# Attention with relative positions: pairs spelled out, w's low parts on another engine, reciprocals and maximum tiles at other steps

**Profile.** One profiled execution on the slowest core, in us unless ns is written; L12 is line 12 of the kernel. 1 busy time (PEld: TensorE's weight loads), 2 busy tenths in 40 slices (PEclk: granted clock), 3 DMA queues, 4 the chain that ended last, 5 costly groups with the idle time before them and its releaser, 6 DMA issues. The chain is left out here.

```text
span 4159.6 us, 54531 instructions
## 1 busy us (share of the span) xinstructions
PE 3902.9 (94%) x17552; PEld 2571.1 (62%) x17552; DVE 1749.0 (42%) x2511; ACT 1848.7 (44%) x1902; POOL 1875.6 (45%) x778
## 2 busy tenths in 40 slices
PE   6999999999987999899999899999999899988999
PEld 5889898898973444454444444444444444446887
DVE  5222213212114555455455455455455455543332
ACT  3212112121125666566566666566566566641111
POOL 1000000000004777688687777677777777770000
PEclk9999999999987999999999999999999999998999
DMA  5333423424347777777777777677677777725554
GB/s 200 129 120 121 146 105 133 145 91 146 106 119 170 161 165 168 162 159 168 160 160 167 153 165 163 147 164 164 150 163 163 155 165 164 158 72 194 192 190 156
DMA packets 522587, 632.09 MB, mean 152 GB/s; under 512 B 291772, under 2 KB 344380, under 8 KB 516600
## 3 DMA queue, kind: packets, MB, share of 16 engines
q1 hardware_dynamic: 500928, 603.39, 56.0%
q10 hardware_dynamic: 21432, 25.81, 2.3%
HBM read 362.48 MB, written 277.59 MB: 154 GB/s over the span
## 5 line engine op out<-in xcount | busy, mean ns | idle before, releaser
L706 POOL TENSOR_TENSOR prob_sum<-prob_sum,prob 128x1024 f32<-128x1024 f32 x576 | 1360.3, 2385 | 381.2 <-ACT prob L800 381.1
L854 DVE TENSOR_REDUCE half_max<-aux 128x1 f32<-128x512 f32 x1504 | 1014.1, 688 | 756.2 <-PE aux L985 753.0
L800 ACT ACTIVATE prob<-ps_s 128x1024 f32<-128x1024 f32 x768 | 776.4, 1025 | 815.1 <-PE ps_s L1023 786.7
L1037 PE MATMUL ps_o<-prob,v 128*64 128x512 f32 x3072 | 761.2, 614 | 17.4 <-issue 17.4
L985 PE MATMUL aux<-shared 128*128 128x512 f32 x1504 | 656.9, 450 | 117.8 <-DVE half_max L854 75.6
L671 POOL MEMSET offs<- 128x128 f32 x1 | 0.2, 205 | 1197.8 <-POOLq L67 1197.8
L985 PEld LDWEIGHTS aux<-shared 128*128 128x128 f32 x1504 | 284.8, 194 | 360.7 <-DVE half_max L854 211.7
L1023 PE MATMUL ps_s<-q_pair,k_crossed 128*128 128x512 f32 x1536 | 496.3, 405 | 0.0
L1023 PE MATMUL ps_s<-q_biased,k_biased 128*128 128x512 f32 x1536 | 491.0, 401 | 0.0
L347 PE MATMUL ps_qkv<-x_hi,w_hi 128*128 128x512 f32 x1152 | 449.8, 390 | 10.2 <-issue 9.2
L347 PE MATMUL ps_qkv<-x_hi,w_lo 128*128 128x512 f32 x1152 | 449.0, 390 | 0.0
(11 more groups left out here) (83 smaller groups left out, 4323.7 us busy)
## 6 DMA issues: line engine op xcount, KB each, us to landing
q_hi_d<-out_slots SPq DMA_DIRECT2D x96, 256.0 KB, 2.1
q_lo_d<-out_slots SPq DMA_DIRECT2D x96, 256.0 KB, 2.3
k_hi_d<-out_slots SPq DMA_DIRECT2D x96, 256.0 KB, 2.1
k_lo_d<-out_slots SPq DMA_DIRECT2D x96, 256.0 KB, 2.3
v_d<-out_slots SPq DMA_DIRECT2D x128, 192.0 KB, 2.0
q_pair<-q_hi_d SPq DMA_DIRECT2D x48, 512.0 KB, 5.0
q_pair<-q_lo_d SPq DMA_DIRECT2D x48, 512.0 KB, 6.6
shared<-q_hi_d SPq DMA_DIRECT2D x48, 512.0 KB, 15.6
```

The costliest lines, as they stand in the source:

```text
L706: nc.gpsimd.tensor_tensor(prob_sum[:, e, :], prob_sum[:, e, :], prob[:, e, kb % SLOTS, :], ALU.add).then_inc(sums[e], 1)
L800: nc.scalar.activation(prob[:, e, kb % SLOTS, :], ps_s[:, e, :], ACT.Exp).then_inc(exp_done, 1)
L854: nc.vector.reduce_max(half_max[:, t:t + 1], aux[:, BANK[t] * HALF:(BANK[t] + 1) * HALF], AX_X).then_inc(max_done, 1)
L1037: mm = nc.tensor.matmul(ps_o[own[e], cols], v[s][:, kb, own[e]], prob[:, e, kb % SLOTS, cols], start=(kb == 0), stop=(kb == KB - 1))
```

**Old kernel.**

| what | value |
|---|---|
| time, median of 3 runs | 4151.14 us (4149.6 to 4160.43) |
| profiled execution, its own time | 4161.37 us |
| span of the profiled execution | 4159.6 us |
| TensorE (PE) matmul busy | 3902.9 us, 94% |
| VectorE (DVE) busy | 1749.0 us, 42% |
| ScalarE (ACT) busy | 1848.7 us, 44% |
| GpSimd (POOL) busy | 1875.6 us, 45% |
| mean granted TensorE clock | 0.972 |

**Task.**

```python
qkv = _gn(x).reshape(B, L, C) @ qkv_w.T + qkv_b            # L = 1024
q, k, v = ...                                             # 12 heads of 64
rel_h_attn = einsum('bnhwc,hkc->bnhwk', q5, rel_h)
rel_w_attn = einsum('bnhwc,wkc->bnhwk', q5, rel_w)
bias = rel_h_attn[..., :, None] + rel_w_attn[..., None, :]
scores = einsum('bnqd,bnkd->bnqk', q, k) * scale + bias
attn = softmax(scores, axis=-1)
out = einsum('bnqk,bnkd->bnqd', attn, v)
return x + out @ proj_w.T + proj_b
```

**Modification.** The loop over pairs becomes straight code. The maximum tiles are dealt out anew: step 0 has six, step 6 six, and steps 5 and 6 have one at each place but the last. w's low parts move from GpSimd to VectorE, into steps 2 and 3. The denominators are loaded at the end of step 2, inverted at the end of step 4, stored and spread in the middle of steps 5 and 6. The transpose of the maxima goes from the beginning of step 7 to the end of step 6, ahead of the local scores. In the last pair VectorE takes the sums of the second head, and the split of the output weights is spread over the steps.

```diff
-        TILE_AT = (((0, 0), (1, 1), (2, 0), (3, 1), (4, 0)),
+        TILE_AT = (((0, 0), (1, 1), (2, 0), (3, 1), (4, 0), (4, 1)),
...
-                   ((0, 1), (0, 0), (1, 1), (2, 0), (3, 1), (4, 0)),
-                   ((0, 1), (0, 0), (1, 1), (2, 0), (3, 1), (4, 0), (4, 1)),
+                   ((0, 1), (1, 0), (2, 1), (3, 0), (4, 1), (4, 0)),
+                   ((0, 1), (1, 0), (2, 1), (3, 0), (4, 1), (4, 0)),
...
         def pairs(engine, pair):
-            for n in range(3):
-                pair(n, n)
-            with engine.Fori(0, NIT // 6 - 1) as j:
-                for i in range(6):
-                    pair(6 * j + 3 + i, (3 + i) % 6)
-            for n in range(NIT - 3, NIT):
+            for n in range(NIT):
                 pair(n, n % 6)
...
 # GpSimd
-            def w_low(n, s, e):
-                ...
-                nc.gpsimd.tensor_tensor(by_row(q_biased[s][w_rows, e, :]), w_raw[:, e],
-                                        words(by_row(q_max[s][w_rows, e, :])), ALU.subtract).then_inc(w_lo_done, 1)
...
             def pair(n, i):
-                if before(n, NIT - 1):
-                    ...
-                    for e in range(2):
-                        w_low(n + 1, 1 - i % 2, e)
-                        pool.wait_ge(w_lo_done, 2 * (n + 1) + e + 1)
                 for kb in range(1, KB):
                     for e in range(2):
+                        if n == NIT - 1 and e == 1:
+                            continue
...
 # ScalarE, in the steps of a pair
                     exp(n, kb, 0)
-                    if kb == 3 and positive(n):
-                        load_denominators(n - 1)
+                    if kb == 5 and positive(n):
+                        store_reciprocals(n - 1)
+                    if kb == 6 and positive(n):
+                        spread_reciprocals(n - 1)
                     exp(n, kb, 1)
...
-                    if kb == 4 and positive(n):
-                        store_reciprocals(n - 1)
-                    if kb == 5 and positive(n):
-                        spread_reciprocals(n - 1)
+                    if kb == 2 and positive(n):
+                        load_denominators(n - 1)
...
 # VectorE
+            def w_low(n, s, e):
+                dve.wait_ge(w_hi_done, 2 * n + e + 1)
+                if positive(SCORES * (n - 1)):
+                    dve.wait_ge(s_done, SCORES * (n - 1))
+                nc.vector.tensor_tensor(by_row(q_biased[s][w_rows, e, :]), w_raw[:, e],
+                                        words(by_row(q_max[s][w_rows, e, :])), ALU.subtract).then_inc(w_lo_done, 1)
+
+            def last_sum(kb):
+                n = NIT - 1
+                dve.wait_ge(exp_done, SCORES * n + 2 * kb + 2)
+                ...
+                    nc.vector.tensor_tensor(prob_sum[:, 1, :], prob_sum[:, 1, :], prob[:, 1, kb % SLOTS, :],
+                                            ALU.add).then_inc(sums[1], 1)
...
                         tiles(first + 1, end)
+                        if before(n, NIT - 1):
+                            w_low(n + 1, 1 - i % 2, 0)
                         if more:
                             h_low(n + 2, 2)
                     else:
                         tiles(first, end)
+                        if kb == 3 and before(n, NIT - 1):
+                            w_low(n + 1, 1 - i % 2, 1)
                         if kb == 3 and more:
                             h_low(n + 2, 3)
-                    if kb == 3 and positive(n):
+                    if last and kb > 0:
+                        last_sum(kb)
+                        if kb > 1:
+                            split_wp(kb - 2)
+                    if kb == 4 and positive(n):
                         invert_denominators(n - 1)
...
 # TensorE
-                if kb == KB - 1 and before(n, NIT - 1):
-                    transpose_max(n + 1)
                 fill(0)
...
                 if kb == 1 and positive(n):
                     denominators(n - 1)
+                if kb == KB - 2 and before(n, NIT - 1):
+                    transpose_max(n + 1)
```

More of the change, by code:

```diff
@@ L673, in _ @@
             nc.gpsimd.memset(mx[:, :], 0.0).then_inc(memsets, 1)
-            def w_low(n, s, e):
-                pool.wait_ge(w_hi_done, 2 * n + e + 1)
-                if positive(SCORES * (n - 1)):
-                    pool.wait_ge(s_done, SCORES * (n - 1))
-                nc.gpsimd.tensor_tensor(by_row(q_biased[s][w_rows, e, :]), w_raw[:, e],
-                                        words(by_row(q_max[s][w_rows, e, :])), ALU.subtract).then_inc(w_lo_done, 1)
             pool.wait_ge(memsets, MEMSETS)
-            for e in range(2):
-                w_low(0, 0, e)
-                pool.wait_ge(w_lo_done, e + 1)
             def pair(n, i):
-                if before(n, NIT - 1):
[L691 to L694, removed]
-                        w_low(n + 1, 1 - i % 2, e)
-                        pool.wait_ge(w_lo_done, 2 * (n + 1) + e + 1)
                 for kb in range(1, KB):
                     for e in range(2):
+                        if n == NIT - 1 and e == 1:
+                            continue
                         pool.wait_ge(exp_done, SCORES * n + 2 * kb + e + 1)
@@ L702, in pair @@
                                 pool.wait_ge(den_done, n)
+                                pool.wait_ge(sums[e], (KB - 1) * n)
                             nc.gpsimd.tensor_tensor(prob_sum[:, e, :], prob[:, e, 0, :], prob[:, e, 1, :], ALU.add).then_inc(sums[e], 1)
@@ L847, in h_low, with split_wp @@
                                         ALU.subtract).then_inc(h_lo_out, 1)
+            def w_low(n, s, e):
[7 more added lines that the diff above has]
+                dve.wait_ge(exp_done, SCORES * n + 2 * kb + 2)
+                if kb == 1:
+                    dve.wait_ge(den_done, n)
+                    nc.vector.tensor_tensor(prob_sum[:, 1, :], prob[:, 1, 0, :], prob[:, 1, 1, :], ALU.add).then_inc(sums[1], 1)
+                else:
+                    dve.wait_ge(sums[1], (KB - 1) * n + kb - 1)
+                    nc.vector.tensor_tensor(prob_sum[:, 1, :], prob_sum[:, 1, :], prob[:, 1, kb % SLOTS, :],
+                                            ALU.add).then_inc(sums[1], 1)
+            def split_wp(k):
+                if k == 0:
+                    dve.wait_ge(k_copied, NIT)
+                    dve.wait_ge(w_in, 32 * NIT)
+                dve.wait_ge(wp_in[k % 4], 16 * (k // 4 + 1))
+                nc.vector.tensor_copy(wp_hi[:, k, :], wp_slots[k % 4]).then_inc(wp_hi_done, 1)
+                dve.wait_ge(wp_hi_done, k + 1)
+                nc.vector.tensor_tensor(wp_lo[:, k, :], wp_slots[k % 4], words(wp_hi[:, k, :]),
+                                        ALU.subtract).then_inc(wp_lo_done, 1)
             def row_max(n, t):
@@ L887, in _ @@
                     nc.vector.tensor_copy(k_biased[s][own[1], e, :], rec[own[1], :]).then_inc(w_hots, 1)
+            for e in range(2):
+                w_low(0, 0, e)
             for c in range(4):
@@ L929, in pair @@
                     normalise(n - 1)
[L930 to L938, removed]
             pairs(dve, pair)
             dve.wait_ge(den_done, NIT)
+            dve.wait_ge(o_done, NIT - 1)
             nc.vector.reciprocal(rec[:, :], aux[:, :]).then_inc(last_rec, 1)
```

**Predicted.** TensorE was taken to bound the stretch. Savings of about 50 us (up to 75 for the reciprocal against some 25 for low parts), 35, 7 and perhaps 10 summed to about -100 us: 4050 us, range 3995 to 4110.

**After the run.** Run time went down by 2.9%.

The kernel with the change takes 4033.47 us (median of 4 runs, 4032.42 to 4035.07) beside 4150.86 us before on the same chip. The ratio is 0.9713, with a 95% interval of 0.9696 to 0.9729, so the change saves 117 us. The profiled execution spans 4033.2 us; before it was 4159.6 us.

What follows compares the result with a forecast made beforehand.

Steps and rivals of the forecast that it cites:

- The loop's jumps: TensorE's issue waits of 25.5 + 17.4 us, six times each, at the loop's jumps back; straight code saves 35 us.
- The denominators' wait: VectorE waits for denominators from memory and TensorE 75.3 us behind it; loading them earlier saves up to 75 us.
- w's low parts on VectorE: Two per pair, off GpSimd: first fits idle time, second delays a step 4 bank 0.6 us, costing some 25 us.
- The end: Sharing the last pair's sums between two engines removes most of the 8.2 us at the end; 7 us taken.
- Tiles and transpose: One maximum tile per place in steps 5 and 6 saves perhaps 10 us; transposing earlier should be neutral.
- The way to a slower time: Straight code stalls TensorE 3 us per pair, low parts eat the reciprocal's gain: about 4190 us; chance of slower 0.05.

**Why the prediction was right in its sum and wrong in its terms.**

The prediction gave 4050 us, with 3995 to 4110; 4033.47 us came out. The direction and range held. The main cause of the gain is TensorE's idle time at two places, the loop's jumps and the wait behind the reciprocals, together with the low clock that stood behind that idle time: with these two waits taken away alone, the kernel went from 4155.26 to 3987.05 us. The prediction named the two places and left out the clock.

- **The clock, the step that is missing.** The prediction summed idle time alone. Before, TensorE ran at half clock for 113 us between 1400 and 3500 us, in stretches that stood behind its waits; after, not at all. Half of that, some 56 us, is time won in which TensorE was recorded as busy: a matmul took 0.47 us there and 0.24 us elsewhere. Idle time taken away plus half of the half-clock time taken away gives 77 us against 80 measured for the pairs spelled out alone, 174 against 168 with the reciprocals moved as well, and 121 against 119.5 for the second low part alone on VectorE. It is an approximation: where the half-clock time did not change, idle time fell short, 37 us against 58 for both low parts on VectorE and 20 against 26 for the first alone.
- **The loop's jumps, mis-sized.** The prediction took 35 us of the 43 us of issue waits (idle time in which TensorE waits for nothing that the profile shows) at the six jumps. Spelling the pairs out alone saved 80 us: all 43, and time at half clock. In each of the twelve waits the trace has a packet of 16384 bytes in an instruction queue, which ends 1.5 to 2.1 us before TensorE goes on. The Trainium skill, Runtime: NRT & Kernel Launch, section Instruction fetch mechanics, says that a taken branch to code that isn't loaded makes the engine wait while it is fetched; the trace agrees, with two waits of 3.8 to 4.5 us and 2.3 to 3.2 us at each jump before and none in the straight code of the pairs.
- **The denominators' wait, right in kind.** The prediction had up to 75 us of TensorE's idle time behind VectorE's reciprocal go. It went. Moving the reciprocals alone saved 63 us with the loop kept, and 89 us with the pairs spelled out.
- **w's low parts on VectorE, mis-sized.** The prediction priced them by another VectorE operation of 1.98 us, let the first fit into idle time, and gave the second 0.6 us per pair, 25 us in all. They took 2.45 us each and cost 58 us: with both back on GpSimd the kernel took 3974.96 us, and with only the first on VectorE 4001.16 us. So the first did not fit: it alone cost 26 us, over 0.5 us per pair in step 3. What the price missed is that such an operation waits for the sum that GpSimd is just running; the 1.98 us already held 0.9 us of this waiting. Taking 5.8 us per pair off GpSimd brought nothing that shows: the one wait of TensorE for GpSimd's sums was that of 8.2 us at the end.
- **The end, mostly lost.** Of the 8.2 us that TensorE waited for the last sums the prediction took 7. That wait fell to 0.2 us, but VectorE's work on the output weights in the last pair held back a reciprocal, ScalarE waited 5.0 us for it and TensorE 4.4 us. From the last transpose to the first output product it took 75.0 us in place of 79.1.
- **Tiles and transpose, nearly nothing.** The prediction gave the smoother tiles 10 us. Between the kernel with only the pairs spelled out and the reciprocals moved and the one that has everything but the low parts on VectorE lie 12 us, 6 in the pairs and 4 at the end; a typical pair takes 47.0 us in both.
- **The way to a slower time.** The prediction feared 3 us of issue stalls per pair in straight code, with the low parts eating what the reciprocal gives back. No such stall was recorded. The 4190 us that it gave for this doesn't follow from its terms: 3 us in each of 48 pairs, less the 52 us of the jumps, the end and the tiles, makes some 4240.

The errors cancelled: the two removed waits, with their clock, were worth 168 us in place of 110 at most, and the low parts took back 58 in place of 25. That the middle of the range came so near is luck.

**What to carry to other kernels.**

Price a wait of TensorE by the idle time and by what the granted clock shows right behind it; here the second came to half as much again or more. Work moved to an engine with idle time in the mean is priced in its own stage, by what it stands in front of there and by what it has to wait for: 58 us were lost by moving work off an engine that TensorE did not wait for. When a change bundles several moves, time each alone: this one would have saved about 180 us without one of its parts.

**What the runs showed of the hardware.**

GpSimd's sums and a two-input VectorE operation on SBUF took turns. Of the 174 low parts that the three kernels with low parts on VectorE record from 1400 to 3500 us, 172 began beside a sum, and each of these ended 1.69 to 1.77 us after that sum; the two that began beside none took 1.93 and 1.94 us. In the whole change the product of `raw` and `rec` ended 1.08 to 1.09 us after the running sum and took 2.02 us in the mean; with the low parts on GpSimd it took 1.22 to 1.23 us wherever no sum ran. The sum that was running kept its 2.4 us; in the whole change, one that began while a low part ran took 3.99 us. The Trainium skill, GPSIMD Engine Reference, section Specifications, says that the two share their interfaces to SBUF, with contention when VectorE reads two SBUF inputs; the trace agrees, and VectorE's low part of the offsets, which reads one input from PSUM, took 0.68 us with or without a sum beside it. On GpSimd a low part of w took 2.90 us.

Waits of only about 2 us had TensorE's clock fall to its lower level behind them, some of them and not others: in the kernel before it fell behind a wait of 1.34 us (at 2331.91 us) and stayed up behind one of 2.40 us (at 3470.83 us), so the length of the wait alone did not decide it. In the whole change, whose recorded waits from 1400 to 3500 us are at most 0.5 us, it stayed at its higher level through that stretch.
